# Adaptive mixture-of-experts kernel: how the places of tokens are counted, where the gates are made, and the order around the first sums

### Which function is being tuned?

```python
logits = xf @ gate_w.T
scores = jax.nn.softmax(logits, axis=-1)
topv, topi = jax.lax.top_k(scores, K)                 # K = 2, E = 8
gates = topv / jnp.sum(topv, axis=-1, keepdims=True)
for j in range(K):
    mask = jax.nn.one_hot(topi[:, j], E, dtype=jnp.int32)
    loc_in = jnp.cumsum(mask, axis=0) - 1 + offset[None, :]
    locs.append(jnp.take_along_axis(loc_in, topi[:, j:j + 1], axis=1)[:, 0])
    offset = offset + mask.sum(axis=0)
loc = jnp.stack(locs, axis=1)
valid = loc < cap                                     # cap = 1024
flat_idx = jnp.where(valid, topi * cap + loc, 0)
disp = disp.at[flat_idx.reshape(-1)].add((xf[:, None, :] * w[:, :, None]).reshape(-1, Dm))
h = jax.nn.relu(jnp.einsum('ecd,ehd->ech', disp.reshape(E, cap, Dm), fc1_w) + fc1_b)
eo = jnp.einsum('ech,ehd->ecd', h, fc2_w) + fc2_b     # D = 512, H = 2048
gathered = eo.reshape(E * cap, Dm)[flat_idx]
out = x + jnp.sum(gathered * (gates * w)[:, :, None], axis=1).reshape(B, S, Dm)
```

### Which lines change?

The places are counted within an expert; the expert goes into the block number by numbers that are 16 apart from expert to expert (`spaced`), and a place beyond the 1024 is thrown out by a minimum on the block. The products of the gates move from VectorE to GpSimd, behind the first gather for the expert loop. `hot` and the gate tiles now lie in the memory of `s2` and `s3`, so the first copy to `s2` waits for the gates; it stands ahead of the high parts of T4 and B22. Twelve idle products stand ahead of the table products. The low parts of the first weights and of the second group's first part stand elsewhere in VectorE's list.

```diff
@@ -167,6 +161,10 @@
         s2 = sb("s2", [P, SLAB])
         s3 = sb("s3", [P, SLAB])
+        hot = s2[:, :].rearrange("p (k e j) -> p k e j", k=TOPK, e=E)
+        wt = s3[:, 0:TJ * E].rearrange("p (j e) -> p j e", e=E)
+        gate_parts = s3[:, TJ * E:TJ * E + 6 * TJ].rearrange("p (n j) -> p n j", n=6)
         x_blk = sb("x_blk", [P, 4, D])
         x_turned = sb("x_turned", [P, SB, Q, P])
         rows = sb("rows", [P, SB, D])
...
@@ -359,8 +357,9 @@
             pool.iota(part_i[:, :], pattern=[[0, 1]], base=0, channel_multiplier=1)
             pool.iota(j1[:, :], pattern=[[1, TJ]], base=1, channel_multiplier=0, allow_small_or_imprecise_dtypes=True)
             pool.iota(first_i[:, :], pattern=[[-1, E]], base=E, channel_multiplier=0)
-            pool.iota(expert_i[:, :], pattern=[[1, E], [0, BLOCKS // E]], base=0, channel_multiplier=0)
-            pool.iota(base_i[:, :], pattern=[[CAP, E]], base=0, channel_multiplier=0).then_inc(consts_ready, 1)
+            pool.iota(expert_i[:, :], pattern=[[1, E], [0, BLOCKS // E]], base=0, channel_multiplier=0).then_inc(consts_ready, 1)
+            pool.iota(spaced[:, :, :], pattern=[[APART, E], [1, BLOCKS // E], [0, 2]], base=0, channel_multiplier=0,
+                      allow_small_or_imprecise_dtypes=True)
...
@@ -393,9 +392,20 @@
                 pool.indirect_dma_start(
                     x0_rows[:, b, :], None, x_rows,
                     bass.IndirectOffsetOnAxis(ap=gather_row[:, b:b + 1], axis=0)).then_inc(x0_in[b], 16)
-            pool.wait_ge(gates_ready, 1)
-            pool.dma_start(gates_dram.rearrange("(p j e) a -> p j (e a)", j=TJ, e=E), gm[:, :, :]).then_inc(gates_stored, 16)
             pool.wait_ge(tables_ready, 1)
+            def make_gates():
+                pool.wait_ge(scores_ready, 1)
+                g, both = gate_parts[:, 3:5, :], gate_parts[:, 5, :].unsqueeze(1).to_broadcast([P, TOPK, TJ])
+                link(pool.tensor_tensor(g, g, both, ALU.mult))
+                for k, to in enumerate((gm, wt)):
+                    ins = pool.tensor_tensor(to[:, :, :], hot[:, k, :, :].rearrange("p e j -> p j e"),
+                                             gate_parts[:, 3 + k, :].unsqueeze(2).to_broadcast([P, TJ, E]), ALU.mult)
+                link(ins)
+                pool.tensor_tensor(gm[:, :, :], gm[:, :, :], wt[:, :, :], ALU.add).then_inc(gates_ready, 1)
+                pool.wait_ge(gates_ready, 1)
+                pool.dma_start(gates_dram.rearrange("(p j e) a -> p j (e a)", j=TJ, e=E), gm[:, :, :]).then_inc(gates_stored, 16)
             def gather_x(V):
...
@@ -441,8 +458,11 @@
             pool.wait_ge(out_init, 16 * CHUNKS)
             gather_x(0)
+            make_gates()
+            store_x(0)
             load_b2(0)
             gather_x(1)
+            store_x(1)
             pool.wait_ge(gates_stored, 16)
             gather_gates(0)
...
@@ -610,13 +630,15 @@
                     odd_bias = b1T[:, e * HT + 2 * g + 1:e * HT + 2 * g + 2]
                     if e and g == 0:
                         seed_c11(G)
+                    act.wait_ge(p6_done, G + 1)
+                    if G == 0:
+                        act.wait_ge(gates_ready, 1)
+                    if G:
+                        act.wait_ge(c12_done, G)
+                    act.activation(s2[:, :], running(G), ACT.Copy).then_inc(s2_ready, 1)
                     if G == 0:
                         y_high(0, T4, 4, y21)
                         y_high(0, B22, 0, y22)
-                    act.wait_ge(p6_done, G + 1)
-                    if G:
-                        act.wait_ge(c12_done, G)
-                    act.activation(s2[:, :], running(G), ACT.Copy).then_inc(s2_ready, 1)
                     if G:
                         keep_c11(N)
                     slab = {1 if e else 2: 0, 5 if e else 6: 1}.get(g)
...
@@ -807,30 +828,23 @@
                     dve.wait_ge(masked, 1)
             dve.wait_ge(consts_ready, 3)
-            link(dve.tensor_tensor_scan(cnt[:, :, :].rearrange("p k j -> p (k j)"),
-                                        carry[:, :, :].rearrange("p k j -> p (k j)"),
-                                        hot[:, :, :, :].rearrange("p k e j -> p (k e j)"), 0.0, ALU.mult, ALU.add))
-            dve.tensor_copy(tot[:, :], cnt[:, :, TJ - 1]).then_inc(counts_ready, 1)
-            link(dve.tensor_scalar(base_kj[:, :, :], st[:, 4:6, :], -float(CAP), float(E * CAP), ALU.mult, ALU.add))
-            w1_low_parts(0, 0)
+            dve.tensor_tensor_scan(cnt[:, :, :].rearrange("p k j -> p (k j)"),
+                                   carry[:, :, :].rearrange("p k j -> p (k j)"),
+                                   hot[:, :, :, :].rearrange("p k e j -> p (k e j)"), 0.0, ALU.mult, ALU.add
+                                   ).then_inc(counts_ready, 1)
+            dve.tensor_scalar(base_kj[:, :, :], st[:, 4:6, :], -float(APART), float(E * APART), ALU.mult, ALU.add)
             dve.wait_ge(ahead_ready, 1)
-            link(dve.tensor_tensor(ahead[:, :].rearrange("p (k e) -> p k e", k=TOPK),
-                                   ahead_ps.rearrange("p (k e) -> p k e", k=TOPK),
-                                   base_f[:, :].unsqueeze(1).to_broadcast([P, TOPK, E]), ALU.add))
-            link(dve.tensor_tensor(cnt[:, :, :], cnt[:, :, :], ahead[:, :].unsqueeze(2).to_broadcast([P, TOPK * E, TJ]),
-                                   ALU.add))
+            link(dve.tensor_tensor(cnt[:, :, :], cnt[:, :, :], ahead_ps.unsqueeze(2).to_broadcast([P, TOPK * E, TJ]), ALU.add))
             link(dve.tensor_tensor(loc[:, :, :], cnt[:, :, :], hot3, ALU.mult))
-            link(dve.reduce_sum(slot1[:, :, :], loc[:, :, :].rearrange("p (k e) j -> p k j e", k=TOPK), X))
-            link(dve.tensor_tensor(place[:, :, :], slot1[:, :, :], base_kj[:, :, :], ALU.subtract))
-            link(dve.scalar_tensor_tensor(slot1[:, :, :], place[:, :, :], float(CAP), slot1[:, :, :], ALU.is_le, ALU.mult))
-            link(dve.tensor_scalar(slot_t[:, :, :], slot1[:, :, :], -0.5 * (P + 1), 1.0 / P, ALU.add, ALU.mult))
+            link(dve.reduce_sum(place[:, :, :], loc[:, :, :].rearrange("p (k e) j -> p k j e", k=TOPK), X))
+            link(dve.tensor_scalar(slot_t[:, :, :], place[:, :, :], -0.5 * (P + 1), 1.0 / P, ALU.add, ALU.mult))
             link(dve.tensor_scalar(block_f[:, :, :], slot_t[:, :, :], float(3 << 22), -float(3 << 22), ALU.add, ALU.add))
-            dve.tensor_scalar(q_f[:, :, :], slot_t[:, :, :], float(3 << 22), 1.0 - float(3 << 22), ALU.add, ALU.add)
-            link(dve.scalar_tensor_tensor(b_f[:, :, :], block_f[:, :, :], -float(P), slot1[:, :, :], ALU.mult, ALU.add))
+            dve.scalar_tensor_tensor(q_f[:, :, :], block_f[:, :, :], float(CAP // P), base_kj[:, :, :], ALU.min, ALU.add)
+            link(dve.scalar_tensor_tensor(b_f[:, :, :], block_f[:, :, :], -float(P), place[:, :, :], ALU.mult, ALU.add))
             def of_pairs(ap, width):
...
@@ -843,14 +857,15 @@
                 if c >= 2:
                     dve.wait_ge(hots_p_ready, c - 1)
                     dve.wait_ge(hots_ready, c - 1)
-                dve.tensor_tensor(hot_t[:, c % 2, :, :, :], numbers[:, :, 0:BLOCKS, :], of_pairs(q_f[:, k, js], BLOCKS),
+                blocks = spaced[:, :, :].unsqueeze(1).to_broadcast([P, JH // 2, BLOCKS, 2])
+                dve.tensor_tensor(hot_t[:, c % 2, :, :, :], blocks, of_pairs(q_f[:, k, js], BLOCKS),
                                   ALU.is_equal).then_inc(hot_t_ready, 1)
                 dve.tensor_tensor(hot_b[:, k, pairs, :, :], numbers, of_pairs(b_f[:, k, js], P), ALU.is_equal)
                 dve.wait_ge(hot_t_ready, c + 1)
                 dve.tensor_tensor(hot_q[:, k, pairs, 0, :, :], hot_t[:, c % 2, :, :, :], of_pairs(j1[:, js], BLOCKS),
                                   ALU.mult).then_inc(hots_ready, 1)
-            w1_low_parts(0, 1)
+            w1_low_parts(0, 0)
             dve.wait_ge(hots_used, 2 * TOPK)
             link(dve.tensor_copy(j_part[:, :], token_ps[:, 0, :]))
             link(dve.scalar_tensor_tensor(token1[:, :], token_ps[:, 1, :], float(TJ), j_part[:, :], ALU.mult, ALU.add))
...
@@ -868,13 +883,8 @@
             link(dve.reciprocal(s1, total))
             link(dve.tensor_tensor(s2_, e2, s1, ALU.mult))
             link(dve.tensor_tensor(both, s1, s2_, ALU.add))
-            link(dve.reciprocal(both, both))
-            g1, g2 = s1, s2_
-            dve.tensor_tensor(g1, s1, both, ALU.mult)
-            link(dve.tensor_tensor(g2, s2_, both, ALU.mult))
-            dve.tensor_tensor(gm[:, :, :], hot[:, 0, :, :].rearrange("p e j -> p j e"), per_e(g1), ALU.mult)
-            link(dve.tensor_tensor(wt[:, :, :], hot[:, 1, :, :].rearrange("p e j -> p j e"), per_e(g2), ALU.mult))
-            dve.tensor_tensor(gm[:, :, :], gm[:, :, :], wt[:, :, :], ALU.add).then_inc(gates_ready, 1)
+            dve.reciprocal(both, both).then_inc(scores_ready, 1)
+            w1_low_parts(0, 1)
             def w1_low(G):
```

(47 more changed lines are left out.)

### What did one profiled run look like?

One profiled execution on the slowest core, in us unless ns is written; L12 is line 12 of the kernel. 1 busy time (PEld: TensorE's weight loads), 2 busy tenths in 40 slices (PEclk: granted clock), 3 DMA queues, 4 the chain that ended last, 5 costly groups with the idle time before them and its releaser, 6 DMA issues.

```text
span 1415.7 us, 18036 instructions
## 1 busy us (share of the span) xinstructions
PE 1377.6 (97%) x6163; PEld 1131.0 (80%) x6163; DVE 1056.1 (75%) x1592; ACT 705.4 (50%) x1058; POOL 309.6 (22%) x329
## 2 busy tenths in 40 slices
PE   8589999999999999999999999999999999999997
PEld 6458888888888888888888888888888888888885
DVE  6898879687877778686886878687796868865443
ACT  5446455544555445455465445454455454644442
POOL 1153203230125103231034202241032200220021
PEclk9699999999999999999999999999999999999999
DMA  8677666656467555466566565575465533553232
GB/s 286 254 173 175 121 139 177 151 116 145 97 177 162 129 112 153 146 139 144 92 178 170 101 138 128 148 166 133 94 178 145 113 75 67 155 119 69 51 102 76
DMA packets 449676, 194.41 MB, mean 137 GB/s; under 512 B 398464, under 2 KB 401673, under 8 KB 447794
## 3 DMA queue, kind: packets, MB, share of 16 engines
q1 hardware_dynamic: 427378, 125.98, 40.2%
q0 software_dynamic: 22208, 67.29, 15.4%
HBM read 153.47 MB, written 39.98 MB: 137 GB/s over the span
## 4 chain that ended last, share of the span: by engine, by line
PE 93%; DVE 2%; SPq 2%; issue 1%; DMA 1%; ACT 1%; POOL 0%; POOLq 0%; ACTq 0%
PE ps L1252 15%; PE ps L1242 15%; PE ps L1246 15%; PE ps L1217 14%; PE ps L1219 14%; PE ps L1218 14%; SPq L258 1%; PE ps L1235 1%; PE ps L1233 1%; PE ps L1234 1%; DMA h<-in_x,gather_row 0%; POOL h L393 0%; DVE yc_lo L914 0%; SPq L282 0%; ACT yc_hi L542 0%
## 5 line engine op out<-in xcount | busy, mean ns | idle before, releaser
L1217 PE MATMUL ps<-yc_hi,w1c_hi 128*128 128x512 f32 x896 | 350.0, 391 | 2.7 <-ACT s L619 1.9
L1218 PE MATMUL ps<-yc_lo,w1c_hi 128*128 128x512 f32 x896 | 349.1, 390 | 0.0
L1219 PE MATMUL ps<-yc_hi,w1c_lo 128*128 128x512 f32 x896 | 349.1, 390 | 0.0
L1246 PE MATMUL ps<-w_hi,h_lo 128*128 128x512 f32 x952 | 254.4, 389 | 0.0
L1252 PE MATMUL ps<-w_lo,h_hi 128*128 128x512 f32 x952 | 254.4, 389 | 0.0
L1242 PE MATMUL ps<-w_hi,h_hi 128*128 128x512 f32 x952 | 254.4, 389 | 0.0
L1246 PEld LDWEIGHTS ps<-w_hi,h_lo 128*128 128x128 f32 x952 | 178.7, 188 | 37.1
L1252 PEld LDWEIGHTS ps<-w_lo,h_hi 128*128 128x128 f32 x952 | 178.7, 188 | 37.1
L1242 PEld LDWEIGHTS ps<-w_hi,h_hi 128*128 128x128 f32 x952 | 178.7, 188 | 37.0
L1217 PEld LDWEIGHTS ps<-yc_hi,w1c_hi 128*128 128x128 f32 x896 | 168.4, 188 | 40.5 <-issue 4.0
L1219 PEld LDWEIGHTS ps<-yc_hi,w1c_lo 128*128 128x128 f32 x896 | 168.5, 188 | 35.4
(11 more groups left out here) (188 smaller groups left out, 1500.4 us busy)
## 6 DMA issues: line engine op xcount, KB each, us to landing
w_raw<-in_L_ffn_fc_w SPq DMA_DIRECT2D x232, 256.0 KB
w_raw<-in_L_ffn_fc_w SPq DMA_DIRECT2D x512, 64.0 KB
slots_dram<-x_blk POOLq DMA_DIRECT2D x28, 512.0 KB
x_blk<-slots_dram SPq DMA_DIRECT2D x224, 64.0 KB
out<-x_all SPq DMA_DIRECT2D x8, 1024.0 KB, 12.6
x_all<-in_x SPq DMA_DIRECT2D x6, 1024.0 KB, 12.6
b_bc<-in_L_ffn_fc_b POOLq DMA_DIRECT2D x8, 256.0 KB
x_all<-in_x SPq DMA_DIRECT2D x4, 256.0 KB, 3.8
```

Source lines behind the costliest of these rows:

```text
L1217: pe.matmul(bank, hi, yc_hi[:, y, q, :], start=first and q == 0, stop=False, skip_group_check=True)
L1218: pe.matmul(bank, hi, yc_lo[:, y, q, :], start=False, stop=False, skip_group_check=True)
L1219: ins = pe.matmul(bank, lo, yc_hi[:, y, q, :], start=False, stop=last and q == 1, skip_group_check=True)
L1246: pe.matmul(eo_s[:, b, :], h_lo[:, c, blk], w2_hi[:, w, :], start=False, stop=False, skip_group_check=True)
```

### What were the times without the change?

| quantity | value |
|---|---|
| time, median of 3 runs | 1419.01 us |
| profiled execution, its time | 1417.95 us |
| profiled execution, span of the core | 1415.7 us |
| TensorE matmul busy | 1377.6 us, 97% of the span |
| VectorE busy | 1056.1 us, 75% |
| ScalarE busy | 705.4 us, 50% |
| GpSimd busy | 309.6 us, 22% |
| mean granted TensorE clock | 0.987 |
| chain that ended last, by engine | TensorE 93%, VectorE 2%, SyncE's queue 2%, issue 1%, DMA 1%, ScalarE 1% |

### Did it help?

Change in run time: -0.24%.

The kernel after took 1414.86 us (median of 10 runs, 1413.36 to 1416.77) against 1418.88 us before (10 runs, 1416.79 to 1420.83). The ratio is 0.9976 with a 95% interval of 0.9968 to 0.9984, that is 3.4 us less, between 2.3 and 4.5. The profiled execution of after has a span of 1413.7 us, granted clock 0.990; that of before 1415.7 us and 0.987.

The account below looks back on a forecast made before the run. TensorE works almost without a break in the expert loop, so prologue gains show nearly whole at the end. Table chain 0.9 plus copy to s2 3.0 gives 3.9; 1419.0 - 4.0 = 1415.0 us, range 1412.8 to 1417.4.

Parts of the forecast that it names:

- The wait: TensorE idles 1.89 us for the first copy to s2; with the copy ahead of two high parts, 1.55 us gained.
- The clock: After TensorE's idle time the clock falls to 0.50; with the gap at 0.35 us it holds, 1.4 us more gained.
- The tables' chain: VectorE's chain building the tables of places loses four small steps; gathers and work behind them start earlier, 0.9 us counted.
- the moved low parts only fill waits: On VectorE in the prologue: the low parts, in their new places, only fill waits.
- The idle products ahead of the tables: Twelve products lift TensorE's clock for the last sixteen table products, 1.89 us: some 0.8 us less, chance a third.
- The other side: GpSimd's gates' products slow VectorE's rotations or come late, delaying the first products some 5 us: 1420 to 1424 us; slower 0.05.

### Why was the prediction right in its sum, and where its steps were not?

The prediction said 1415.0 us; 1414.86 was measured. The main cause of the gain is the place of one copy in ScalarE's list. The first running sum was ready, but its copy to s2 stood behind the making of two high parts, and TensorE waited 1.89 us for it. Moved alone, in the kernel before, the copy brought 1415.48 us against 1418.38, ratio 0.9983 (0.9974 to 0.9992). With that one move taken back, the kernel after took 1416.88 us, ratio 0.9995 (0.9986 to 1.0004): the rest of the change is worth 0.7 us by the ratio, at most 2.0 by its interval.

- **The wait, forecast 1.55 us: right.** TensorE was said to wait, after the move, only for the low part of the next operand (T3, a difference or sum of half matrices). It waits 0.39 us, for that low part. From the first sum of half matrices to the copy of the second running sum to s3, three kernels with the copy to s2 late, in whose trace the clock stayed up, need 11.55 or 11.56 us, and four with it early 10.04 to 10.12: the wait is worth 1.5 us.

- **The clock, forecast 1.4 us more: right in kind, wrong in being certain.** In the trace of before TensorE's granted clock fell from 1.00 to 0.50 (2.4 to 1.2 GHz) behind the idle time, and the next six products took 2.9 us. The prediction took this for a fixed cost of the gap. It isn't: with the copy put back in the kernel after, TensorE was idle for 1.94 us and the clock stayed at 1.00. In the stretch from the first sum to the copy to s3 the trace of before needs 12.78 us where those with the gap and no fall need 11.56: the fall costs 1.2 us when it comes. Of twelve runs of the kernel after with the copy put back four were 1 to 4 us longer than the rest at a mean clock lower by 0.004; with six products in the gap none of eleven was. That difference in the clock is over three times the 0.0012 that the fall in the trace of before takes off the mean, so in those four runs the clock was low in other places too. The kernel before has the same spread: of 53 runs beside the experiments the 25 with a mean clock of 0.987 or below have a median of 1420.1 us, the other 28 one of 1417.5. So not all of these 2.6 us belong to this gap either. The Trainium skill's page "TensorE: Matmul & The Clock Gate", section "Part 1: The HAM clock gate", says that the clock follows a free-running watch on the array's activity, so that the point at which it rises varies between runs of one kernel. If the fall follows the same watch, the same gap is punished in some runs only, and these traces agree: 1.89 us of idle time with the clock falling in one, 1.94 us without it in another.

- **The tables' chain, forecast 0.9 us: right at the chain, given back behind it in the traces.** From the reduction of the logits to the copy of the tables' sums the kernel after needs 23.56 us and not 24.44, and that 0.88 us repeats in three variants of after, whose last sixteen table products took 1.89 us as well (23.53 to 23.57). ScalarE's first term of the rotation, which needs two gathers, begins 31.22 us behind the reduction instead of 31.62 (75.25 - 44.03 and 74.18 - 42.56): 0.4 us. And at the first sum nothing is left: 49.98 us behind the reduction in the trace of before with six products in the gap, 50.15 in that of after. The 0.80 us by which the traces of before (50.95) and after differ there is partly a late gather in the trace of before, where VectorE waited 0.6 us between two rotations.

- **The step that failed: "the moved low parts only fill waits".** One of the three did. The low part of the second weight group (0.95 us) left a place ahead of the first rotation, where VectorE waits 1.74 us in the trace of after, for one between the first two rotations, where VectorE has no wait. Put back alone, it gave 1414.05 us against the 1414.86 of after, ratio 0.9965 (0.9955 to 0.9976) against 0.9976 (0.9968 to 0.9984), and 0.47 us less to the first sum in the trace: the trace shows it, the times only lean that way. The third, of 1.16 us, now runs while GpSimd issues the second gather; that issue takes 1.52 us instead of 0.94, in all five traces that have the move. At the third gather this has taken 0.58 of the 0.88 us. From the fourth on it is 0.36, because in before the third issue was the long one (1.16 us), beside the last of the gates' products on VectorE. The low part of 0.95 us, in its new place, met a later gather in the same way, and there a run moved it: with it put back, that gather's issue took 0.95 us again, where it takes 1.44 to 1.54 in the four traces that have it there.

```profile
69.92 1.16 DVE L791 TENSOR_TENSOR w1c_lo<-w1t,w1c_hi 128x1024 fp32r<-128x1024 f32 x1
70.37 1.52 POOL L392 DMA_INDIRECT h<-in_x,gather_row  x1 [0.30 <-issue]
...
80.72 0.95 DVE L786 TENSOR_TENSOR w1c_lo<-w1t,w1c_hi 128x768 fp32r<-128x768 f32 x1
80.95 1.54 POOL L416 DMA_INDIRECT x_blk<-in_x,gather_row  x1 [0.30 <-issue]
```

With the low part of 0.95 us put back:

```profile
80.38 0.95 POOL L416 DMA_INDIRECT x_blk<-in_x,gather_row  x1 [0.30 <-issue]
```

The Trainium skill's page "SBUF — State Buffer", section "SBUF: two separate sides", says that VectorE and GpSimd share a pair of ports as an exclusive lock, which a VectorE operation with two inputs in SBUF can hold against a GpSimd operation that reads SBUF. These rows agree in kind: a low part has two inputs in SBUF, and the gather reads its row numbers there. For the low part of 1.16 us the cause of the longer issue is taken over from the other; no run moved it by itself.

- **The idle products ahead of the tables, given a third of a chance of 0.8 us: they brought nothing that shows.** In the trace of after the clock was up for the first batches (1.09 us) and down again for the last (1.89 us), the only one on the path. Without the twelve products the kernel took 1414.34 us, ratio 0.9973 (0.9962 to 0.9984), where after has 0.9976.

- **The other side, gates' products on GpSimd that come late or slow VectorE: did not happen.** They ran from 82.52 to 85.2 us, 15 us before the copy that waits for them, and the rotation beside them took 5.04 us as it had taken 5.05.

```profile
82.52 0.33 POOL L401 TENSOR_TENSOR s<-s 128x64 f32<-128x64 f32 x1
82.93 0.76 POOL L403 TENSOR_TENSOR gm<-s 128x256 f32<-128x256 f32 x1
83.65 0.78 POOL L403 TENSOR_TENSOR s<-s 128x256 f32<-128x256 f32 x1
84.51 0.72 POOL L406 TENSOR_TENSOR gm<-gm,s 128x256 f32<-128x256 f32 x1
```

So that the sum came out at 1415.0 is in part luck: two of its terms were counted too surely, the clock's, which an execution pays only at times, and the tables', of which nothing is left at the first sum in these traces. The medians differ by 4.0 us and the ratio says 3.4, between 2.3 and 4.5; the wait is 1.5 us of it, and the copy's move with all that hangs on it 2.4 us (1.1 to 3.7). How the remainder divides between the clock, at this gap and elsewhere, and the rest of the change, these runs don't settle. With six products in the gap of both, the rest of the change brought 1.5 us by the medians (1417.12 and 1415.63), though the stretch from the reduction to the copy to s3 was as long in both traces (61.54 and 61.61 us). Some of it lies where no term of the sum looked: the time of a run is longer than the core's span by 2.3 to 2.4 us (medians) in the kernels with before's prologue and by about 2.0 us in the five with that of after. That is some 0.3 us outside the span, and no run shows which edit brings it. What stays open as well is the start: the reduction began between 42.3 and 43.1 us in three traces with before's prologue and between 42.5 and 44.0 in five with that of after. In the trace of after TensorE waited 1.64 us, until 9.95 us, for a piece of the input, and the clock fell behind it; whether GpSimd's longer list of constants has a part in it was not tried.

### What carries over to other kernels?

In an engine that works through a list in order, look for the instruction that the bottleneck waits for and ask what stands ahead of it in the list that nobody needs yet; here one such exchange was worth 2.4 us by itself, and all the rest of the change 0.7 us by its ratio. Work is free only in the place where its engine waits: name that wait with its length before moving anything into it, and look whether the old place had one. Read the gain of a stretch from an event just ahead of it to one just behind it, in several executions, since two spans also differ by what happens outside.

### What did the runs show of the hardware that was not expected?

The same stretch ran at either clock in different executions of nearly the same list. The last sixteen table products took 1.89 us in the traces of before and after, but 1.09 us in that of before with only the copy moved, an edit that acts over 30 us later:

```profile
62.44 1.88 PE L1185 MATMUL ps<-hot_q,hot_b 128*128 128x128 bf16 x16 [0.45 <-DVE hot_q L850]
64.78 1.09 PE L1185 MATMUL ps<-hot_q,hot_b 128*128 128x128 bf16 x16 [0.46 <-DVE hot_q L850]
```

So that trace needs 23.62 instead of 24.44 us from the reduction of the logits to the copy of the tables' sums, with the long chain still in place. A single pair of traces can thus show 0.8 us here, and 1.2 us at the first copies, that come from when the clock rose or fell and not from the edit.

The lengthened gather issues have a pattern. In thirteen issues of the eight traces a VectorE operation with two inputs in SBUF was running when the issue began, and the issue ended 0.81 to 0.83 us after that operation's end: at 71.89 us behind the low part's end at 71.08 in after, at 72.20 behind 71.38 in before. Others of about 0.95 us began beside VectorE's rotations, which read one operand from PSUM. Not every operation with two inputs did it: in before the product of 0.63 us that makes the first gates, one of whose inputs is broadcast, began at 69.78 us, and the issue from 69.79 took 0.94.
